# A linear-attention stage: the next batch's projections are put behind the sums, and VectorE forms the inverse deviations

## The edit

The loops of the linear stage are put in another order. TensorE does the queries, keys and values of batch i+1 right behind the sums of batch i, and turns the front rows of batch i+2 at the end of the iteration; the turned rows of batch i-1 and their logits come later than before. VectorE combines batch i+2 in one piece between the mask by head and the division of batch i. The inverse deviations, of GpSimd before (a power and one Newton step), are formed on VectorE by `inverse_deviation`, which stands at L1592 to L1605 and counts 12 operations. ScalarE writes the normalised rows in one pass from X with bias and scale, where it centred them in one pass and scaled them in a second. The diff is complete but for the list of semaphores.

```diff
@@ -691,15 +690,6 @@
             def linear(L):
                 f = ffn_of(L + 1)
 
-                def deviation_of(b, s_in, s_out, n):
-                    a = [LN[:, k, b * GT:b * GT + GT] for k in range(12)]
-                    pool.wait_ge(s_in, n)
-                    chain(pool.tensor_tensor(a[9], a[6], a[7], ALU.pow))
-                    chain(pool.tensor_tensor(a[10], a[9], a[9], ALU.mult))
-                    chain(pool.tensor_tensor(a[11], a[10], a[6], ALU.mult))
-                    chain(pool.tensor_scalar(a[10], a[11], -0.5, 1.5, ALU.mult, ALU.add))
-                    pool.tensor_tensor(a[1], a[9], a[10], ALU.mult).then_inc(s_out, 1)
-
                 def dispatch(r, half):
                     pool.wait_ge(s_row, NG * f + r + 1)
                     pool.wait_ge(s_slot, NG * f + r + 1)
@@ -709,15 +699,11 @@
                             send(L + 1, t, k)
 
                 pool.wait_ge(s_cleared2, 16 * E1)
-                for i in range(-1, NG + 2):
+                for i in range(NG + 2):
                     if batch(i - 2):
                         dispatch(i - 2, 0)
-                    if batch(i + 1) and i + 1 >= FRONTS:
-                        deviation_of(i + 1, s_l1v, s_l1d, i + 2 - FRONTS)
                     if batch(i - 2):
                         dispatch(i - 2, 1)
-                    if batch(i):
-                        deviation_of(i, s_l2v, s_l2d, i + 1)
 
             def attention(L):
 
@@ -1031,29 +1017,18 @@
             def linear(L):
                 f = ffn_of(L + 1)
 
-                def centre(rows, b, s, s_mid, n):
-                    act.wait_ge(s, n)
-                    for j in range(GT):
-                        t = b * GT + j
-                        ins = act.activation(rows[:, j, 0:D], X[:, t, :], ACT.Identity, bias=LN[:, 8, t:t + 1])
-                    ins.then_inc(s_mid, 1)
-
-                def scale(rows, b, s_mid, s_in, s_out, n):
-                    act.wait_ge(s_mid, n)
+                def scale(rows, b, s_in, n, s_out):
                     act.wait_ge(s_in, n)
                     for j in range(GT):
                         t = b * GT + j
-                        ins = act.activation(rows[:, j, 0:D], rows[:, j, 0:D], ACT.Identity, scale=RSTD[:, t:t + 1])
+                        ins = act.activation(rows[:, j, 0:D], X[:, t, :], ACT.Identity,
+                                             bias=LN[:, 8, t:t + 1], scale=RSTD[:, t:t + 1])
                     ins.then_inc(s_out, 1)
 
-                def front_centre(b):
+                def front_scale(b):
                     if b >= FRONTS:
                         act.wait_ge(s_l1t, b - 1)
-                        centre(XS[:, b % 2], b, s_l1v, s_l1m, b + 1 - FRONTS)
-
-                def front_scale(b):
-                    if b >= FRONTS:
-                        scale(XS[:, b % 2], b, s_l1m, s_l1d, s_l1x, b + 1 - FRONTS)
+                        scale(XS[:, b % 2], b, s_l1d, b + 1 - FRONTS, s_l1x)
                     elif b >= 2:
                         front_single(b)
 
@@ -1083,11 +1058,8 @@
                     act.wait_ge(s_la, b + 1)
                     act.activation(LAT[:, b % 2], bank(7), ACT.Copy).then_inc(s_lat, 1)
 
-                def batch_centre(r):
-                    centre(XR[:, 0, r * GT:r * GT + GT], r, s_l2v, s_l2m, r + 1)
-
                 def batch_scale(r):
-                    scale(XR[:, 0, r * GT:r * GT + GT], r, s_l2m, s_l2d, s_l2x, r + 1)
+                    scale(XR[:, 0, r * GT:r * GT + GT], r, s_l2d, r + 1, s_l2x)
 
                 def batch_rows(r):
                     act.wait_ge(s_l2t, r + 1)
@@ -1100,20 +1072,23 @@
                     act.activation(XR[:, 1, r * GT:r * GT + GT, 0:D], XR[:, 0, r * GT:r * GT + GT, 0:D], ACT.Copy)\
                        .then_inc(s_row, 1)
 
-                for i in range(-1, NG + 1):
+                front_rows(0)
+                features(0)
+                front_rows(1)
+                for i in range(NG + 1):
                     if batch(i - 1):
-                        batch_centre(i - 1)
                         batch_scale(i - 1)
+                    if batch(i + 1):
+                        features(i + 1)
+                    if batch(i - 1):
                         batch_rows(i - 1)
-                        second_rows(i - 1)
-                    if batch(i + 1):
-                        front_centre(i + 1)
                     if batch(i):
                         out_rows(i)
-                    if batch(i + 1):
-                        front_scale(i + 1)
-                        front_rows(i + 1)
-                        features(i + 1)
+                    if batch(i - 1):
+                        second_rows(i - 1)
+                    if batch(i + 2):
+                        front_scale(i + 2)
+                        front_rows(i + 2)
 
             for L, kind in enumerate(SUBLAYERS):
                 if kind in (FFN0, FFN1):
@@ -1457,8 +1432,10 @@
 
                 def turn_front(b):
                     pe.wait_ge(s_l1x, b + 1)
-                    if b >= 2:
-                        pe.wait_ge(s_l2c, b - 1)
+                    if b > 0:
+                        pe.wait_ge(s_l1c, b)
+                    if b >= 3:
+                        pe.wait_ge(s_l2c, b - 2)
                     for j in range(GT):
                         mm = pe.transpose(bank(0, P * j, P * j + P), XS[:, b % 2, j, :], ident)
                     mm.then_inc(s_l1t, 1)
@@ -1514,7 +1491,7 @@
 
                 def turn_rows(r):
                     pe.wait_ge(s_l2x, r + 1)
-                    pe.wait_ge(s_l1c, min(r + 2, NG))
+                    pe.wait_ge(s_l1c, min(r + 3, NG))
                     for j in range(GT):
                         mm = pe.transpose(bank(0, P * j, P * j + P), XR[:, 0, r * GT + j, 0:D], ident)
                     mm.then_inc(s_l2t, 1)
@@ -1533,25 +1510,30 @@
                 def ranks(r):
                     rank_tokens(bank(4, 0, GT * E1), r, E1, NG * f + r + 1)
 
-                for i in range(-1, NG + 1):
+                turn_front(0)
+                queries(0)
+                keys_values(0)
+                turn_front(1)
+                for i in range(NG + 1):
                     if batch(i):
                         sums(i)
+                    if batch(i + 1):
+                        queries(i + 1)
+                        keys_values(i + 1)
+                    if batch(i):
+                        numerators(i)
                     if batch(i - 1):
                         turn_rows(i - 1)
                     if batch(i):
-                        numerators(i)
+                        turn_out(i)
                     if batch(i - 1):
                         logits(i - 1)
                     if batch(i):
-                        turn_out(i)
                         project(i)
-                    if batch(i + 1):
-                        turn_front(i + 1)
+                    if batch(i + 2):
+                        turn_front(i + 2)
                     if batch(i - 1):
                         ranks(i - 1)
-                    if batch(i + 1):
-                        queries(i + 1)
-                        keys_values(i + 1)
 
             for L, kind in enumerate(SUBLAYERS):
                 if kind in (FFN0, FFN1):
@@ -1589,7 +1571,7 @@
                     ins.then_inc(s_comb, 1)
                     dve.wait_ge(s_comb, NG * g + b + 1)
 
-            def inverse_deviation(b):
+            def inverse_deviation(b, s_done=s_fn):
 
                 cols = slice(b * GT, b * GT + GT)
                 a = [LN[:, k, cols] for k in range(12)]
@@ -1602,7 +1584,7 @@
                     chain(dve.scalar_tensor_tensor(out=a[1] if n == 2 else a[2], in0=a[11], scalar=1.5, in1=a[2],
                                                    op0=ALU.add, op1=ALU.mult))
                 dve.scalar_tensor_tensor(out=a[8], in0=a[0], scalar=-1.0, in1=a[1],
-                                         op0=ALU.mult, op1=ALU.mult).then_inc(s_fn, 1)
+                                         op0=ALU.mult, op1=ALU.mult).then_inc(s_done, 1)
 
             def moments(b):
                 t0 = b * GT
@@ -2039,14 +2021,6 @@
                 f, E = ffn_of(L + 1), E1
                 chain(dve.memset(LV[:, :, :, D:D + 1], 1.0))
 
-                def lin_moments(b, s):
-                    t0 = b * GT
-                    a = [LN[:, k, t0:t0 + GT] for k in range(12)]
-                    chain(group_stats(t0))
-                    chain.many(*[dve.bn_aggr(LN[:, 0:10:9, t], BST[:, t, :]) for t in range(t0, t0 + GT)])
-                    dve.tensor_scalar(a[8], a[0], -1.0, None, ALU.mult)
-                    dve.tensor_scalar(a[6], a[9], LN_EPS, None, ALU.add).then_inc(s, 1)
-
                 def features(b):
                     u = b % 2
                     dve.wait_ge(s_lqe, b + 1)
@@ -2084,7 +2058,8 @@
```

(21 more changed lines are left out.)

## The computation

```python
x = x + 0.5 * _L1_ffn_ref(_layernorm(x), ...)   # 16 experts: combined per batch
x = x + _L1_attn_ref(_layernorm(x), Wq, Wk, Wv, Wo)
x = x + 0.5 * _L1_ffn_ref(_layernorm(x), ...)   # its router needs the rows just made

def _L1_attn_ref(x, Wq, Wk, Wv, Wo):            # b = 8, n = 512, d = 128, 16 heads of 8
    q = elu((x @ Wq.T).reshape(b, n, H, HD)) + 1
    k = elu((x @ Wk.T).reshape(b, n, H, HD)) + 1
    v = (x @ Wv.T).reshape(b, n, H, HD)
    kv = einsum('bnhd,bnhm->bhdm', k, v)
    k_sum = k.sum(axis=1)
    numerator = einsum('bnhd,bhdm->bnhm', q, kv)
    denominator = einsum('bnhd,bhd->bnh', q, k_sum)[..., None]
    return (numerator / (denominator + 1e-6)).reshape(b, n, d) @ Wo.T
```

## Baseline

| what | value |
|---|---|
| median of three runs | 1561.16 us (1551.18 to 1562.68) |
| profiled execution, its own time | 1561.48 us |
| span of the profile | 1559.7 us |
| TensorE busy | 1202.7 us (77%) |
| VectorE busy | 827.4 us (53%) |
| ScalarE busy | 733.5 us (47%) |
| GpSimd busy | 729.1 us (47%) |
| linear-attention stage, from the first copy of turned rows to the last residual | 1203.90 to 1349.12 us |

### One profiled run, no edit

The page is one execution under the profiler, slowest core; times in us unless marked ns, Lnnn a source line. Parts: engine busy times, 40 slices in busy tenths (PEclk is TensorE's granted clock), DMA queues, the critical chain, the costliest instruction groups (busy, mean ns, idle before and its releaser), DMA issues.

```text
span 1559.7 us, 23276 instructions
## 1 busy us (share of the span) xinstructions
PE 1202.7 (77%) x7328; PEld 799.6 (51%) x7328; DVE 827.4 (53%) x2695; ACT 733.5 (47%) x1492; POOL 729.1 (47%) x968
## 2 busy tenths in 40 slices
PE   3229997389999999999809988429999676569984
PEld 3228896122232332332308988418888565448884
DVE  7602222688999998978322366632127366412224
ACT  3214443157677677667614455214444455324441
POOL 3785444021223544544353557754554166635542
PEclk9999998579999999999959999759999777579998
DMA  9237775443554454342035777424576012125576
GB/s 281 81 111 218 211 230 151 127 135 107 152 158 120 131 151 123 81 142 59 10 123 171 239 217 244 160 65 151 174 221 213 3 51 97 35 88 177 183 231 195
DMA packets 164073, 226.83 MB, mean 145 GB/s; under 512 B 20656, under 2 KB 123440, under 8 KB 163952
## 3 DMA queue, kind: packets, MB, share of 16 engines
q1 hardware_dynamic: 125488, 177.19, 38.3%
q0 software_dynamic: 18304, 37.65, 7.0%
q10 hardware_dynamic: 20160, 10.50, 2.3%
HBM read 152.81 MB, written 72.20 MB: 144 GB/s over the span
## 4 chain that ended last, share of the span: by engine, by line
PE 50%; DVE 20%; DMA 10%; POOL 8%; issue 6%; ACT 4%; SPq 2%; DVEq 0%; POOLq 0%; ACTq 0%
PE PS L1222 15%; PE PS L1232 15%; DVE arena L1923 8%; DMA arena<-dispatched 6%; POOL dispatched L643 6%; PE PS L1322 4%; PE PS L1297 4%; PE PS L1212 2%; DMA YC<-expert_out 2%; DVE X L1583 2%; PE PS L1285 2%; DVE BST L1573 1%; PE PS L1307 1%; ACT arena L972 1%; PE PS L1476 1%
## 5 line engine op out<-in xcount | busy, mean ns | idle before, releaser
L898 ACT ACTIVATE arena<-PS,arena 128x256 f32<-128x256 f32 (+1 forms) x568 | 268.6, 498 | 409.9 <-PE PS L1222 401.6
L668 POOL DMA_INDIRECT expert_out<-arena x316 | 303.3, 960 | 331.6 <-issue 234.8
L972 ACT ACTIVATE arena<-PS 128x512 f32<-128x512 f32 x512 | 286.0, 595 | 131.7 <-PE PS L1297 130.5
L1232 PEld LDWEIGHTS PS<-arena 128*128 128x128 f32 x2528 | 304.6, 192 | 16.8 <-issue 3.7
L1923 DVE TENSOR_REDUCE arena<-PS 128x2 f32<-128x1024 f32 x256 | 302.1, 1218 | 14.6 <-PE PS L1309 14.1
L1232 PE MATMUL PS<-arena 128*128 128x128 f32 x2528 | 306.9, 276 | 3.0 <-DVE arena L1789 3.0
L1222 PE MATMUL PS<-arena 128*128 128x256 f32 (+1 forms) x1136 | 303.9, 411 | 0.0
L1789 DVE TENSOR_TENSOR arena<-PS,arena 128x256 f32<-128x256 f32 (+1 forms) x142 | 64.5, 454 | 391.2 <-PE PS L1232 391.2
L1222 PEld LDWEIGHTS PS<-arena 128*128 128x128 f32 x1136 | 209.3, 194 | 45.3 <-issue 3.6
L643 POOL DMA_INDIRECT dispatched<-arena x192 | 185.8, 968 | 82.1 <-issue 60.0
L1297 PE MATMUL PS<-arena 96*128 96x512 bf16 x512 | 170.5, 389 | 7.5 <-ACT arena L972 3.6
(11 more groups left out here) (247 smaller groups left out, 1268.6 us busy)
## 6 DMA issues: line engine op xcount, KB each, us to landing
arena<-experts SPq DMA_DIRECT2D x142, 578.0 KB
qk_products<-arena SPq DMA_DIRECT2D x48, 384.0 KB, 4.0
arena<-qk_products SPq DMA_DIRECT2D x64, 288.0 KB
arena<-dispatched SPq DMA_DIRECT2D x110, 129.0 KB, 2.5
dispatched<-FILL SPq DMA_DIRECT2D x32, 322.5 KB, 3.7
YC<-expert_out SPq DMA_DIRECT2D x36, 256.0 KB, 3.4
arena<-qk_products SPq DMA_DIRECT2D x64, 128.0 KB, 5.0
YC<-expert_out ACTq DMA_DIRECT2D x28, 256.0 KB, 4.8
```

Source lines behind the costliest of these rows:

```text
L668: pool.indirect_dma_start(YK, bass.IndirectOffsetOnAxis(ap=ID[:, s:s + 1], axis=0), YS[:, s, :], None).then_inc(s_yo[r], 16)
L898: act.activation(HT[:, tau % PAIR, q, 0:S * P], hidden_chunk(S, q), func, bias=WE[:, r, 2 * DFF + q:2 * DFF + q + 1]).then_inc(s_g, 1)
L972: act.activation(PT[:, G % 2, j, k, :], bank(4 + k % 2), ACT.Exp, scale=float(1.0 / np.sqrt(HD))).then_inc(s_exp, 1)
L1232: mm = pe.matmul(bank(6, P * s, P * s + P), HT[:, tau % PAIR, q, P * s:P * s + P], WE[:, r, DFF + q * D:DFF + q * D + D], start=(q == 0), ...
```

## Expected

VectorE was taken to bound the linear stage at about 20.7 us a batch, against 18.2, in the four batches making a front: 10 us more. With 1 us for the others, 1561 + 11 = 1572 us, range 1563 to 1579.

## On the chip

The edit cost 1.1% of the run time.

The changed kernel took 1575.61 us (median of ten runs, 1568.49 to 1578.54) against 1557.46 us (ten runs, 1551.18 to 1566.95). The ratio is 1.0112, with a 95% interval of 1.0088 to 1.0137: slower by 17 to 18 us. The profiled execution took 1571.9 us, with a span of 1570.1 us.

What follows compares the result with a forecast made beforehand.

Steps and rivals of the forecast that it cites:

- The projections leave the chain: Linear-attention stage: next batch's queries, keys and values, front's turning and ScalarE's feature passes leave the chain, about 5 us a batch.
- the wait for the sums: VectorE in a batch making a front: waiting for TensorE's sums, whose features it has just made, put at 1.7 us.
- A batch with a front takes 20.7 us: Linear stage, batches making a front: VectorE's work, waits and gaps bind the cycle at about 20.7 us, against 18.2.
- the added 4.3 us: VectorE, batch making a front: two inverse deviations, less the two small operations they replace, add about 4.3 us of work.
- The four batches with a front cost 10 us: Linear stage: the four batches making a front, bound by VectorE, take 10 us more together.
- The other batches stay near where they were, say 1 us more in all: Linear stage, batches without combining: they stay near their old times, about 1 us more in all.
- The tail: End of the linear stage: GpSimd's sends start at most half a microsecond later.
- The way to the other side: TensorE's denser runs keep the high clock, two waits fall under 2 us, 20 us batches vanish: about 1557 us; no separate chance.

## Afterwards

### Why the prediction was right, and what was mis-sized

The prediction was a slower kernel, 1572 us in a range of 1563 to 1579, because VectorE would bind the stage with the inverse deviations in its fixed order. The kernel took 1575.61 us, and that is the cause. The change itself was sized too small: 11 us were forecast, and it cost 17 to 18. The forecast was added to 1561.16 us, a median of three runs that was 3.7 us above the median of ten, and that luck hid more than half of the shortfall. The likeliest outcome was put at a change within 1% (a chance of 0.66); the kernel came out slower by 1.12%, the outcome that was given 0.29.

**The main cause.** The twelve small dependent steps of an inverse deviation, 2.3 us twice in a batch that makes a front and once in any other, were moved from GpSimd, where they hid behind other work, to VectorE, which in the new order is the engine that nearly everything waits for. With the new order kept and the inverse deviations put back on GpSimd, the kernel took 1552.6 us, ratio 0.9955 to the kernel before, and a batch with a front took 17.0 us in place of 21.2. The four combinations of order and engine:

| ratio to the kernel before | deviations on GpSimd | deviations on VectorE |
|---|---|---|
| old order | 1 | 1.0095 |
| new order | 0.9955 | 1.0112 |

All but the kernel before also have ScalarE's single pass. The lower row therefore compares the engine of the deviations alone, while the upper row and the left column hold the effect of the single pass too, which was not separated.

On VectorE the deviations cost 0.95% (15 us) in the old order, and 1.57% (24 us) in the new one, where the next layer norm's inverse deviation is exposed too. In the old order VectorE had a wait ahead of the features that took it in. It is the one in brackets in this line of the kernel before:

```profile
1317.21 0.69 DVE L2055 SCALAR_TENSOR_TENSOR arena<-PS,arena 128x512 f32<-128x512 f32 x1 [2.84 <-ACT arena L1079]
```

Two more Newton steps in each inverse deviation added another 16 us to the changed kernel, 14 of them the steps themselves. An operation on four columns takes VectorE 0.16 us, and dependent ones start 0.20 us apart. The Trainium skill, "VectorE: DVE Perf Modes", section "Rules for kernel authors", has it that for chained operations it is their count that should be brought down. This case agrees: there were 12 for 2, and six more in each inverse deviation cost those 16 us.

**"The projections leave the chain": right for the batches with a front, wrong for the others.** It was estimated that the queries, keys and values, the front's turning and the feature passes, about 5 us a batch, would leave the chain. In the four batches that make a front they did. In the three others that have a batch behind them, the queries and the keys and values (1.71 and 1.92 us in one of them) now stand between the sums and the numerators, and VectorE waits 3.8 to 4.9 us for the numerators, where it waited 2.2 to 2.4 us before. Even with the deviations on GpSimd, a batch with a front took 17.0 to 17.5 us, no less than the quick batches of before (17.2 us), as VectorE, with the wait for the sums, was by then the limit. What the new order gains, 7 us with the single pass, lies by the profile in the two batches that took 20.3 us before, with the projections on the chain at TensorE's low clock. In the kernel before the queries (L1470) and the keys and values (L1476) of such a batch are

```profile
1292.72 2.07 PE PS L1470 x2
1294.80 3.43 PE PS L1476 x8
```

With the new order and GpSimd's deviations no batch took more than 17.5 us from one batch's sums to the next, and those two batches account for 6.5 us; over the others the gains and losses nearly cancel.

**"A batch with a front takes 20.7 us": it took 21.2.** The sum was 16.4 of work, 1.7 for the sums, 1.6 for the turned output and the logits, 1.0 of gaps. Measured in the batch that starts at 1288.54: 15.8 of work, 2.2 for the sums, 1.8 for the logits and, by difference, 1.4 of gaps. Work and gaps together are nearly as forecast, 17.2 for 17.4; the added 4.3 us had been taken from first start to end, so that they held the gaps between their own steps. The wait for the sums is the term that was mis-sized here. It was read from batches in which TensorE's clock rose midway (1.6 to 1.7 us, at a mean granted clock of 0.63 to 0.70), while the changed kernel ran the sums in 2.09 us in all eight batches.

**"The four batches with a front cost 10 us": they did. "The other batches stay near where they were, say 1 us more in all": they cost 5.** This is the term that was mis-sized most. The four batches in which a front is made took 75.0 us before (sums that start at 1263.85 and 1338.82) and 85.0 after (1246.57 and 1331.57). The forecast had 18.2 us a batch for before, where it was 18.7, and 20.7 for after, where it was 21.2 (21.0 to 21.8), so two errors of 0.5 us cancelled. The other four took 61.5 us before and 66.6 after, up to the last residual: 18.0, 17.0, 17.0 and 9.6 us before, 16.3, 19.3, 20.0 and 10.9 after. They too have the next layer norm's inverse deviation on VectorE, 2.3 us in each that is followed by another batch, and the forecast gave 1 us for all of them. With the deviations put back on GpSimd and the order kept, the two that took 19.3 and 20.0 us took 16.9 and 17.1. Why the last one grew by 1.3 us stays open. The tail was given up to half a microsecond and added 0.7. Together that is 15.8 us in the two profiles; what the medians have beyond it, some 2 us, is placed by no profile.

**The way to the other side did not open.** TensorE was to keep the high clock with its work in denser runs. It did not: VectorE's long piece leaves it idle for 6.3 to 6.8 us ahead of the sums in the last six batches (3.2 us before), and the sums ran at a granted clock of 0.50, the 1.2 GHz level, in all eight. The Trainium skill, "TensorE: Matmul & The Clock Gate", Part 1, says that a gate sets that clock to one of two levels by how busy the engine has been recently, and the trace agrees, with 2.09 us for the sums behind such a gap. Against the 1.6 to 1.7 us of before it cost 0.5 us a batch.

### What to carry to other kernels

When a stage is reordered to fill the waits of one engine, add up that engine's new work first, and count dependent operations on tiny tiles by their start-to-start time (0.20 us here), not by their busy time. Work on another engine, off the chain, was free here although it takes about as long there; moved to the engine that everything waits for, it got a price. Ask of every batch which of the added steps it has, as here those without a front had one of the two. Time the parts of a change apart: here the new order with ScalarE's single pass was a gain of 0.45%, hidden under a loss of 1.6%.

### What the runs showed of the hardware

Slower steps on VectorE can cost more than themselves through TensorE's clock. With two more Newton steps in each inverse deviation the stage grew by 16.3 us, for 13.0 us of added steps. The turned output and the logits took 1.11 and 1.72 us after 4.61 us of idling, and 0.66 and 0.96 us after 3.23 us. The idle time just ahead does not decide it alone: in the last batch of that run the turned output took 1.12 us after only 0.78 us of idling, behind sums that had themselves run at the low clock after 7.97 us.

GpSimd took 1.04 us for its power operation on four columns, and 0.20 us for each of the small operations behind it, so an inverse deviation there was 2.2 us from 1286.36 to 1288.52 in the kernel before, about the 2.3 us of VectorE. With the deviations on GpSimd, two VectorE operations on four columns that don't depend on each other started 0.08 us apart (1289.16 and 1289.24). In the changed kernel dependent ones started 0.20 us apart (1294.88 and 1295.08).
